# Token variances, value sums, first squares and last scores in another order

**Profile.** How to read it: one execution, slowest core, us unless ns; L and a number is a source line. 1 busy time by engine, 2 the same in 40 slices (tenths; PEclk the granted TensorE clock), 3 DMA queues, 4 the chain that set the end, 5 groups by cost and what they waited for, 6 DMA issues and landing times.

```text
span 617.5 us, 18542 instructions
## 1 busy us (share of the span) xinstructions
PE 575.9 (93%) x5363; PEld 464.3 (75%) x5363; DVE 511.4 (83%) x1618; ACT 507.1 (82%) x1543; POOL 326.3 (53%) x561
## 2 busy tenths in 40 slices
PE   5998679999999999999999989999999999999997
PEld 2654335677777777777777878888888889888885
DVE  1689968999899999999977789888888888888774
ACT  2889745988888888888889669888888888888874
POOL 2326774987777777777779343333333333333220
PEclk9999855999999999999999999999999999999999
DMA  4530000111111111111111000000000000000001
GB/s 122 120 83 19 5 2 1 14 15 16 14 13 13 13 13 13 13 13 13 13 15 16 11 1 15 26 27 24 25 25 25 25 25 23 23 25 26 26 28 49
DMA packets 71229, 15.23 MB, mean 25 GB/s; under 512 B 61535, under 2 KB 70884, under 8 KB 71176
## 3 DMA queue, kind: packets, MB, share of 16 engines
q1 hardware_dynamic: 70618, 14.49, 11.4%
q10 hardware_dynamic: 558, 0.14, 0.1%
HBM read 5.21 MB, written 6.14 MB: 18 GB/s over the span
## 4 chain that ended last, share of the span: by engine, by line
PE 67%; DVE 8%; ACT 7%; issue 4%; DMA 1%; ACTq 0%; DVEq 0%; SPq 0%
PE bank L989 8%; PE bank L1442 8%; PE bank L1334 5%; PE bank L873 5%; PE bank L1383 5%; PE bank L977 4%; PE bank L1396 4%; PE bank L1416 3%; PE bank L881 3%; PE bank L1417 3%; PE bank L1365 3%; PE bank L888 3%; PE bank L933 3%; PE bank L1348 2%; ACT rnT L1050 2%
## 5 line engine op out<-in xcount | busy, mean ns | idle before, releaser
L1187 POOL TENSOR_TENSOR kl<-kf,kh 125x768 f16<-125x768 f32 x64 | 105.2, 1643 | 9.4 <-POOL kh L1181 0.2
L1005 ACT ACTIVATE kf<-bank,ln 125x384 f32<-125x384 f32 x128 | 74.6, 584 | 22.5 <-PE bank L881 22.3
L1181 POOL CAST kh<-kf 125x768 f16<-125x768 f32 x64 | 52.7, 824 | 38.4 <-ACT kf L1005 24.4
L1734 POOL TENSOR_TENSOR f_rstd<-f_vare,neg_half 125x1 f32<-125x1 f32 x64 | 37.3, 582 | 64.3 <-DVE f_vare L1610 63.9
L1470 ACT ACTIVATE f_prob<-bank,f_nmax 125x125 f32<-125x125 f32 x192 | 67.5, 363 | 4.3 <-DVE f_nmax L1542 3.8
L1062 DVE TENSOR_REDUCE mx_all<-bank 125x384 f32 (+1 forms) x128 | 67.5, 549 | 1.8 <-issue 1.4
L989 PE MATMUL bank<-w_vo,rnT 84*125 84x192 f32 x256 | 58.0, 349 | 10.0 <-ACT rnT L1050 8.5
L1062 DVE TENSOR_REDUCE mxk<-bank 125x6 f32<-125x384 f32 x128 | 65.1, 548 | 1.3 <-PE bank L873 1.1
L989 PEld LDWEIGHTS bank<-w_vo,rnT 84*125 84x125 f32 x256 | 39.6, 187 | 22.8 <-ACT sq L1046 13.3
L873 PE MATMUL bank<-w_q,ysT_all 84*125 84x384 bf16 x128 | 45.8, 364 | 2.2 <-DVE mxk L1062 1.1
L873 PE MATMUL bank<-w_ke,ysT_all 84*125 84x384 bf16 x128 | 45.4, 365 | 0.0
(11 more groups left out here) (245 smaller groups left out, 2110.1 us busy)
## 6 DMA issues: line engine op xcount, KB each, us to landing
out<-h_all SPq DMA_DIRECT2D x64, 93.8 KB
xg<-in_x SPq DMA_DIRECT2D x16, 195.3 KB
cbd<-csqz SPq DMA_DIRECT2D x128, 24.0 KB, 1.9
f_w<-in_f_w SPq DMA_DIRECT2D x1, 304.0 KB
f_w<-in_f_w SPq DMA_DIRECT2D x2, 152.0 KB
wqk_a<-in_wq SPq DMA_DIRECT2D x1, 144.0 KB
wqk_a<-in_wk SPq DMA_DIRECT2D x1, 144.0 KB
wv_a<-in_wv SPq DMA_DIRECT2D x1, 144.0 KB
```

The costliest lines, as they stand in the source:

```text
L1005: nc.scalar.activation(kf[u % 2][:, half * HALF:(half + 1) * HALF], B_X[half][0:S, 0:HALF], ACT.Exp, bias=ln4[0:S, :]).then_inc(a["ek"], 1)
L1181: nc.gpsimd.tensor_copy(kh[(j - KQ) % 2][0:S, :], kf[(j - KQ) % 2][:, :]).then_inc(g["kh"], 1)
L1187: nc.gpsimd.tensor_tensor(kl[(j - KQ) % 2][0:S, :], kf[(j - KQ) % 2][:, :], kh[(j - KQ) % 2][0:S, :], ALU.subtract).then_inc(g["kl"], 1)
```

**Timings so far.**

- median of 3 runs: 618.98 us (617.65 to 621.09)
- the profiled execution: time, span: 619.26 us, 617.5 us
- TensorE (PE) busy: 575.9 us, 93% of the span
- VectorE (DVE) busy: 511.4 us, 83%
- ScalarE (ACT) busy: 507.1 us, 82%
- GpSimd (POOL) busy: 326.3 us, 53%
- chain that ended last, by engine: PE 67%, DVE 8%, ACT 7%, issue 4%

**Reference program.**

```python
h = mfcc @ w_proj + b_proj                         # tokens
x = _layernorm(h)                                  # variances of the tokens
q, k, v = split_heads(x @ Wq), split_heads(x @ Wk), split_heads(x @ Wv)
data_dash = einsum('bhsd,md->bhsm', data_normalizer * data, proj)
diag = 0.5 * data_normalizer ** 2 * sum(data * data, axis=-1)      # squares
stab = max(data_dash, axis=-1)                     # for queries
stab = max(data_dash, axis=(-2, -1))               # for keys
feature = ratio * (exp(data_dash - diag - stab) + EPS)             # EPS on keys: value sums
ctx = einsum('bhsm,bhsd->bhmd', kp, v)
h = h + (einsum(qp, ctx, d_inv)) @ Wo
# experts on _layernorm(h): the first of three has its queries convolved
qe = conv(qe, conv_w) + conv_b
att = softmax(masked(qe @ ke.T * scale))
h = h + combined @ Wp + bp
```

**Patch.** The last variances of the tokens are computed ahead of the group before; the first half of the value sums is made one step earlier in the token stage, the second half by attention's TensorE in its second step. ScalarE squares before it copies the sums, and loads the table of the exponential in the fourth step. The bank that attention cleared at its start is cleared at the end of the token stage. In the fifth step the third piece of scores and its maximum go ahead of the transposed maximum. In the experts the last convolution ends one step sooner, and four instead of three examples have their scores a step ahead.

```diff
@@ tokens, tensor
-            def value_sums(k):
-                lo, hi = (0, BATCH // 2, BATCH - G)[k], (BATCH // 2, BATCH - G, BATCH)[k]
-                if k == 0:
-                    pe.wait_ge(a_h, NG)
-                pe.wait_ge(g_yk, hi // G)
-                n = lo * (NY + 1) % (BATCH // 2 * (NY + 1))
+            def value_sums():
+                pe.wait_ge(a_h, NG)
+                pe.wait_ge(g_yk, NG // 2)
                 for r in range(3):
...
+                    nc.tensor.matmul(B_HY[0][0:1, 0:BATCH // 2 * (NY + 1)], onesb[0:S, 0:1], yk_all[0:S, 0:BATCH // 2, r, :],
+                                     start=(r == 0), stop=(r == 2))
...
-                if t >= NG + 4:
-                    value_sums(t - NG - 4)
+                if t == NG + 3:
+                    value_sums()
                 weights(t)
@@ tokens, vector: products, variances, floors hold the three former pieces of code
                 w, c = t - 4, t - 5
+                if w == NG - 1:
+                    products(w)
+                    variances(w)
+                    floors(w)
                 if there(c, NG):
...
-                if there(w, NG):
...
+                if there(w, NG) and w < NG - 1:
+                    products(w)
...
                 weights(t)
+            nc.vector.memset(B_W[1][:, :], 0.0)
@@ attention, tensor
+            if opening(t - 5) and c == 0:
+                pe.wait_ge(d["off"], 1)
...
+            if opening(t - 4):
+                dash(t, 2)
             if j == 0 and there(t - 4, BATCH):
...
                 nc.tensor.transpose(B_M[0][0:S, MB:MB + G * HEADS], stab[:, :].broadcast_to([G * HEADS, S]),
                                     ident[0:G * HEADS, 0:G * HEADS]).then_inc(p["stab"], 1)
-            if there(t, BATCH):
+            if there(t, BATCH) and not opening(t - 4):
                 dash(t, 2)
...
             if there(t, BATCH):
                 dash(t, 3)
+            if opening(t - 1):
+                for r in range(3):
+                    last = nc.tensor.matmul(sums(1), onesb[0:S, 0:1], yk_all[0:S, BATCH // 2:BATCH, r, :],
+                                            start=(r == 0), stop=(r == 2))
+                last.then_inc(p["ysum"], 1)
@@ attention, scalar
-        act.wait_ge(d["clear"], 1)
...
-            if opening(t):
-                for half in range(2):
-                    nc.scalar.activation(whole(half), sums(half), ACT.Copy).then_inc(a["ysum"], 1)
-                act.wait_ge(g["zero"], 1)
-                nc.scalar.activation(first_exp[:, :], ln4[:, :], ACT.Exp)
...
                 nc.scalar.activation(sq[j % 2][:, :], B_RAW[0:S, 0:2 * DIM], ACT.Square, scale=0.125 ** 0.5).then_inc(a["sq"], 1)
+            if opening(t):
+                nc.scalar.activation(whole(0), sums(0), ACT.Copy).then_inc(a["ysum"], 1)
+            if opening(t - 2):
+                act.wait_ge(p["ysum"], 1)
+                nc.scalar.activation(whole(1), sums(1), ACT.Copy).then_inc(a["ysum"], 1)
+            if opening(t - 3):
+                act.wait_ge(g["zero"], 1)
+                nc.scalar.activation(first_exp[:, :], ln4[:, :], ACT.Exp)
@@ attention, vector
-        nc.vector.memset(B_R[:, :], 0.0).then_inc(d["clear"], 1)
...
+            if opening(t - 4):
+                maxima(t, j, i, 2)
             if j == 0 and there(t - 4, BATCH):
-                if there(t, BATCH):
+                if there(t, BATCH) and not opening(t - 4):
                     dve.wait_ge(p["dash"], 4 * t + 3)
...
-                maxima(t, j, i, 2)
+                if not opening(t - 4):
+                    maxima(t, j, i, 2)
                 maxima(t, j, i, 3)
@@ experts
-    TAIL, AHEAD = BATCH - 8, BATCH - 3
+    TAIL, AHEAD = BATCH - 8, BATCH - 4
...
+    LAST_CONV = ((0, TA), (1, TA + 1), (2, TA + 2), (None, 0))
...
-            n, lag = CONV[(j - TA) % 4]
+            n, lag = CONV[(j - TA) % 4] if not isinstance(t, int) or t < BATCH + TA - 2 else LAST_CONV[(j - TA) % 4]
```

More of the change, by code:

```diff
@@ L496, in weights @@
                     last.then_inc(c_pe, 1)
-            def value_sums(k):
-                lo, hi = (0, BATCH // 2, BATCH - G)[k], (BATCH // 2, BATCH - G, BATCH)[k]
-                if k == 0:
-                    pe.wait_ge(a_h, NG)
-                pe.wait_ge(g_yk, hi // G)
-                n = lo * (NY + 1) % (BATCH // 2 * (NY + 1))
+            def value_sums():
+                pe.wait_ge(a_h, NG)
+                pe.wait_ge(g_yk, NG // 2)
                 for r in range(3):
-                    nc.tensor.matmul(B_HY[min(k, 1)][0:1, n:n + (hi - lo) * (NY + 1)], onesb[0:S, 0:1], yk_all[0:S, lo:hi, r, :],
-                                     start=(r == 0), stop=(r == 2), skip_group_check=True)
+                    nc.tensor.matmul(B_HY[0][0:1, 0:BATCH // 2 * (NY + 1)], onesb[0:S, 0:1], yk_all[0:S, 0:BATCH // 2, r, :],
+                                     start=(r == 0), stop=(r == 2))
             pe.wait_ge(ident_in, 16)
@@ L665, in _, with products, variances, floors @@
         def _(dve):
+            def products(w):
+                dve.wait_ge(a_h, w + 1)
+                nc.vector.tensor_tensor(yu[:, :, :], h_all[:, gsl(w), DIM:HW], h_all[:, gsl(w), HW:HX], ALU.mult)\
+                    .then_inc(d_yu, 1)
+            def variances(w):
+                dve.wait_ge(d_yu, w + 1)
+                nc.vector.reduce_sum(var[:, :], yu[:, :, :], AX).then_inc(d_sum, 1)
+            def floors(w):
+                dve.wait_ge(d_sum, w + 1)
+                if due(w - 1):
+                    dve.wait_ge(g_rstd, w - 1)
+                nc.vector.tensor_scalar(vare[w % 2][:, :], var[:, :], 0.0, LN_EPS, ALU.max, ALU.add).then_inc(d_var, 1)
             link = Chain(dve, sem("weight_chain"))
@@ L746, in _ @@
                                             ALU.mult).then_inc(d_y, 1)
-                if there(w, NG):
-                    dve.wait_ge(a_h, w + 1)
-                    nc.vector.tensor_tensor(yu[:, :, :], h_all[:, gsl(w), DIM:HW], h_all[:, gsl(w), HW:HX], ALU.mult)\
-                        .then_inc(d_yu, 1)
+                if there(w, NG) and w < NG - 1:
+                    products(w)
                 if there(c, NG):
@@ L753, in _ @@
                     nc.vector.tensor_copy(z[:, :, 0:3, :], y4.broadcast_to([S, G, 3, NY])).then_inc(d_y, 1)
-                if there(w, NG):
-                    dve.wait_ge(d_yu, w + 1)
-                    nc.vector.reduce_sum(var[:, :], yu[:, :, :], AX).then_inc(d_sum, 1)
+                if there(w, NG) and w < NG - 1:
+                    variances(w)
                 if there(c, NG):
@@ L812, in attention @@
     rnT = [sb(f"rnT{i}", [HH * NY, 2, S]) for i in range(2)]
-    names = ["raw", "dash", "mxT", "stab", "z", "ek", "eq", "ctx", "num", "back", "rnT", "proj"]
+    names = ["ysum", "raw", "dash", "mxT", "stab", "z", "ek", "eq", "ctx", "num", "back", "rnT", "proj"]
     p = {n: sem(f"p_{n}") for n in names}
     a = {n: sem(f"a_{n}") for n in ("ysum", "sq", "ek", "eq", "z", "csum", "nT", "rnT")}
-    d = {n: sem(f"d_{n}") for n in ("clear", "dg", "max", "stab", "off", "cbd", "rden", "rn", "h")}
+    d = {n: sem(f"d_{n}") for n in ("dg", "max", "stab", "off", "cbd", "rden", "rn", "h")}
     g = {n: sem(f"g_{n}") for n in ("kh", "kl", "off", "offq", "sum", "zero")}
@@ L1141, in step @@
             if opening(t):
-                pool.wait_ge(a["ysum"], 2)
                 for half in range(2):
+                    pool.wait_ge(a["ysum"], half + 1)
                     value_sums(half)
```

**Predicted.** The loops were taken as mostly TensorE-bound, VectorE pacing attention's first examples, then TensorE at half clock. Terms 0.6 + 1.1 + 0.6 + 0.3 = 2.6 us, from 618.98 to 616.4 us, between 614.3 and 618.2 us.

**Effect.** Change in run time: -0.42%.

| | before | after |
|---|---|---|
| median | 618.32 us (22 runs) | 616.04 us (614.52 to 618.67, 22 runs) |
| ratio, 95% interval | | 0.9958 (0.9946 to 0.9971) |
| the profiled execution: time, span | 619.26, 617.5 us | 616.08, 614.2 us |
| TensorE (PE) busy | 575.9 us, 93% | 573.8 us, 93% |

The ratio is 2.6 us of 618.3, with its interval 1.8 to 3.3 us. The two profiled executions lie 3.3 us apart, so part of what one trace shows beside the other is not the change; I come back to that.

The account below looks back on a forecast made before the run.

Parts of the forecast that it names:

- the experts' end: End of the experts: scores one example sooner remove TensorE's 0.39 us wait; with the last convolution ahead of VectorE work, 0.3 us gained.
- The token stage's end: End of the token stage: value sums moved forward and into attention let ScalarE's last copy close the stage, 0.6 us gained.
- The first squares: Attention's opening: squares ahead of ScalarE's copies and table load start VectorE's sums of squares sooner, 1.1 us gained.
- The third maximum: Attention's opening: a third maximum put before VectorE's 0.64 us wait for the transposed maximum fills it, 0.6 us gained.
- The clock: After attention's opening: TensorE's clock rise near 110 us moves with the work, keeping 2.3 us; earlier rise, another microsecond or two.
- The strongest way to the other side: After the denser opening: clock returns some 12 us later in the work, eating the gain, ending near 621 us; no separate chance.

**Why the prediction was right.**

The main cause of the measured 2.6 us is that attention's opening starts and runs sooner. In the two profiled executions attention's first matmul came 0.66 us sooner after ScalarE's last copy of the token stage began (0.89 instead of 1.55 us), and from that matmul to GpSimd's first low part of the keys (GpSimd splits the key features into a high and a low half-precision part) it took 20.18 instead of 21.70 us. With value sums, clear and ScalarE's opening put back, the first sum of squares went from 83.94 back to 85.55 us and that low part from 101.63 to 103.20 us. The median went from 616.04 to 617.32 us, but the intervals of the two ratios overlap, and the changed kernel took 616.93 us when it ran again: that the opening is the cause is shown by the traces, and the times do not contradict it. The rest comes from the experts' end, 0.53 us. Together that is 0.66 + 1.52 + 0.53 = 2.7 us, where the prediction had 2.6 and the ratio says 2.6 (1.8 to 3.3). That the sums agree to a tenth is partly luck: one term was 0.16 us too large, another 0.23 too small.

- **The token stage's end, forecast as 0.6 us.** Right: 0.66 us. TensorE's sums outlasted ScalarE's last copy, and now that copy is the last work. With the sums and the clear put back the first matmul came 1.55 us after that copy again, although the earlier variances stayed; what the variances are worth by themselves was not tried.
- **The first squares, forecast as 1.1 us.** The size was right: from attention's first matmul to the first sum of squares it took 2.48 instead of 3.60 us. The reason given, squares put ahead of the copies and the table load, was not needed for it. With the first copy and the load of 1.28 us put back ahead of the squares, that stretch stayed at 2.48 us and the opening lost 0.27 us in the third example. The first ten executions of that kernel had a median of 618.6 us, with a late transfer in the one that was profiled; run again beside the changed kernel it took 616.61 against 616.93 us. What held the squares before was a sum: the wait until 82.61 us for VectorE to clear a bank, two copies (1.01 us) and the load. VectorE's four maxima hide nearly 2 us of ScalarE's work, and with the clear out of the way and one copy fewer the load fits beneath them. Squares first, with the clear left in its old place, was not tried.
- **The third maximum, forecast as 0.6 us.** Mis-sized: 0.44 us. The wait of 0.64 us before the transposed maximum is gone, but the fourth scores now come behind the transposition on TensorE, and VectorE waits 0.20 us for them. Removing a wait lets the next one show.
- **The clock.** The prediction kept its sum by letting the clock's rise move with the work, took TensorE at half clock for the bound of what comes next, and said that an earlier rise would give another microsecond or two. This step failed. The rise came some 6 us sooner, 4 us beyond the work, and gave nothing. The lead over the kernel before was 2.02 us at the first example's low part of the keys, at half clock in both kernels, and 2.06 us at the thirteenth's. In another execution of the changed kernel the clock rose 4 us later, and from attention's first matmul to the thirteenth low part it took 63.48 instead of 63.45 us. GpSimd was the bound there: it worked without a break from 103.75 us to 131 us (from 105.77 us in the kernel before), and with its clears moved into an idle stretch its low parts came 2.3 us sooner by the eighth example. So a faster TensorE had nothing to give. With value sums, clear and ScalarE's opening put back, the clock rose ahead of GpSimd's last wait before that stretch, and the wait was 0.21 instead of 0.48 us: this fits a gain of a quarter of a microsecond, as long as GpSimd still waits. Nor does the time of the changed kernel follow the clock over its 22 executions: the median is 616.04 us for the 8 with a mean granted clock up to 0.972, 616.08 us for the 9 at 0.974 or 0.975, and 615.41 us for the 5 above, two of which took over 618 us.
- **The experts' end, forecast as 0.3 us.** Mis-sized: 0.53 us. From VectorE's 57th maximum of the experts' scores to its last addition the kernel took 26.23 us, and 26.76 us with the end put back. TensorE's wait of 0.39 us for the exponentials before a score is gone. The cost foreseen for the earlier convolution came too: TensorE now waits 0.29 us for an addition of VectorE, where it waited 0.08 us. These two are worth 0.18 us; most of the rest is TensorE's busy time over the same 205 matmuls, 24.94 instead of 25.28 us. Why these run closer together stays open.

The strongest way to the other side, a clock that comes back later behind a denser opening, did not show in the changed kernel's traces. A fall of the clock did show in one execution with the table load first, behind a late transfer; it belongs to the scatter below and not to the change.

**What to carry to other kernels.**

Before taking work off one engine's list, count how much of it the waiting engine's own work hides: of a wait, two copies and a table load it was enough here to take away the wait and one copy, and moving the load gained nothing more. A lead won in an opening reaches the end whole only where the next bound (here GpSimd) was waiting for that same opening, and a faster engine helps only while that bound still waits for it; ask at each later stretch which engine works without a break. And where single executions scatter by 2 us, read half microseconds from milestones in the traces and let the timed runs only confirm the sum.

**What the runs showed of the hardware.**

Small transfers often landed late where a load of instructions was under way. The page of the kernel after lists one of the instruction queues (packets, MB, share of 16 engines):

```profile
q8 instruction: 21, 0.34, 0.2%
```

That is 16 KB each. The small transfers of the contexts take 1.9 us from issue to landing in the median; in the execution of the kernel with the table load first in which TensorE waited 1.96 us the longest took 4.0:

```profile
DMA to landing us min/median/max: 1.9/1.9/4.0
```

In the traces of all eight profiled executions (1,024 such transfers) 77 of the 126 that were under way at the same time as a 16 KB load of instructions took over 2.4 us, and 4 of the other 898. Which transfers are late differs in part from one execution to the next. Mostly nothing waits for them; where it was the fourth transfer, which the first numerators need, TensorE waited 1.96 and 1.75 us, in two of the eight. Behind the first of these waits the granted clock fell to half; behind the second it stayed at full. The 24th transfer took 2.85 to 3.40 us in six executions, and TensorE waited 0.26 to 0.80 us for it, the longer the transfer took; in the other two it took 1.95 and 1.96 us, and there was no wait. That a load of instructions causes the delay is seen as this coincidence and was not tried by itself, nor was it shown that it makes up the whole scatter of 614 to 620 us. The Trainium skill, "Runtime: NRT & Kernel Launch", section "Instruction fetch mechanics", says that a sequencer fetches 16 KiB blocks over a DMA queue of its own and that the cost is mostly hidden. The size agrees with these packets. As for the cost, these traces show delays of other transfers beside the loads, of which most held nothing up.

The switch of ScalarE's table took 1.31 us in all: in the kernel with the table load ahead of the first squares the copy ended at 81.79 us (81.23 + 0.56), the load took 1.28 us, and the first exponential began at 83.10 us. The Trainium skill, "ScalarE: Activation LUTs", section "What ACT_TABLE_LOAD costs", has about 1283 ns for the load and about 1380 ns more for a drain; the load agrees, and of a drain no trace of this case shows anything. Here the measurement decides.
